# An adaLN transformer block on one core: setup joined with the main program, modulation products in column strips, rounding and sums of the weights moved

## The chip, the core and the metric

The kernel runs on one core of one Trainium2 chip. The metric is the device time of one execution in microseconds (us), here the median of three runs.

## What is computed

Four batches of 512 tokens with 512 features pass through one block: attention with low-rank queries and keys, then a feed-forward part whose three weight matrices are rounded to -1, 0 or 1.

```python
mod = (_silu(L0_c) @ L0_wmod).reshape(L0_c.shape[0], 6, 1, -1)
sa, ca, ga, sb, cb, gb = (mod[:, 0], mod[:, 1], mod[:, 2], mod[:, 3], mod[:, 4], mod[:, 5])
ga = (2 * (ga >= 0) - 1) * jnp.maximum(jnp.abs(ga), 0.25)      # gb in the same way
h = _layernorm(x, axis=-1) * (1 + ca) + sa
x = x + ga * attention(h)        # q = rms(h @ wq_a.T) @ wq_b.T, 32 heads, rotary part, causal softmax
h = _layernorm(x, axis=-1) * (1 + cb) + sb
x = x + gb * ffn(h)              # (gate(h) * up(h)) @ down
# gate, up, down: scale = mean(|w|); w -> round(clip(w / (scale + 1e-5), -1, 1)) * scale
```

## The kernel before, in words

The program is written engine by engine, with semaphores between the engines; nothing is scheduled by a compiler. It has two blocks. All engines leave the first (line 456) before any enters the second.

**The first block (L457 to L716) is the setup.** SP queues all loads in one order: the modulation matrix `wmod` in four pieces (`stage`, `stage_c`), the tokens of batch 0 (`x_sb`), the raw gate weights (`gate_raw`, 2752 KB), the two factors of the absorbed query weights (`wqn_t`, `wkn_t`), `wa_sb`, small constants, `up_raw`, `wq_sb`, and, after a wait, `down_raw` (L461 to L483). The tables `cos_t` and `sin_t` come last (L489, L490), since they share memory with `wkn_t`. TensorE forms the modulation as six products with four active columns each (L570, contraction in four steps), transposes rows of batch 0 (L329), builds the absorbed query weights (L599) and projects to the latents (L337). ScalarE sums the absolute values of each weight matrix in four instructions (L538); TensorE adds them over partitions (L577); VectorE makes thresholds (L633 to L646), rounds the gate weights in four pieces (L656, L658), computes norms and latents (L401 to L421), the low part of the keys (L429) and the first five pieces of the up weights (`ternary_up`, L439, L441).

**The second block is the main program.** Its lead-in for batch 0 follows the table `START`. A piece of kind X, Y makes queries (L1006) that VectorE multiplies by the rotary tables (L1262, four products) or ScalarE copies (L895); POOL adds them (L818, L821); SP spreads the sums over partitions with three DMAs (`raw<-st`, L739); ScalarE rounds them (`qh`, L904). D computes maxima of the scores by blocks (L1015, reduced at L1277), M transposes them (L1022), ScalarE copies them out (L911) and SP sends them into `qh` (L767). With these the scores (L1039 to L1041) can run. Then four batches of eight groups of four heads follow, in the fixed order of `PE_GROUP`: scores, exponentials (L917), maxima of the next group, sums (L1047), values (L1054). A group's weight product (kind G, L1147) is made in batch 0 only, and so is the rounding of the down weights, one eighth in each group (`ternary_down`, L1305). The feed-forward part of a batch overlaps the lead-in of the next.

```python
START = [("X", 0), ("Y", 0), ("D", 0), ("D", 1), ("X", 1), ("D", 2), ("D", 3), ("Y", 1), ("D", 4), ("M", 0)]
...
sums(0, gate_raw, 16)
act_rows(act, 0, 0, 4)
act_rows(act, 0, 1, 6)
act_latents(act, 0, 4)
```

Of the kernel before, what the change touches and what calls it, by code (L numbers as in the profile page):

```python
# [13 lines left out]
P = 128  # L14
# [54 lines left out]
START = [("X", 0), ("Y", 0), ("D", 0), ("D", 1), ("X", 1), ("D", 2), ("D", 3), ("Y", 1), ("D", 4), ("M", 0)]  # L69


def paired(order):

    out, n = [], 0
    for kind, i in order:
        out.append((kind, i, 6 - 2 * (n % 2), n))
        n += kind != "N"
    return out


def rows_of(ic):
    return min(P, I - ic * P)


def adaln_block(nc, x, wa, wqn, wkn, wqp, wv, wo, wg, wu, wd, qln, kvln, cT, wmod, cos, sin2, cost, sint, out, mod_dram):
# [21 lines left out]
    wkn_t, _ = place("wkn_t", (NOPE, H, KVR), at=top[0])  # L107
# [3 lines left out]
    st, e = place("st", (P, 5, S), at=top[0])  # L111
    below_u, _ = place("below_u", (P, S), BF16, at=e)
    mrow, _ = place("mrow", (B, 6, D))
    junk, e = place("junk", (P, IC * D // 4 // 2), at=top[0])
    below, _ = place("below", (P, 2, KC * I // 4), at=e)
# [10 lines left out]
    stage_c, _ = place("stage_c", (P, KC, 2 * D), at=top[0])  # L126
# [5 lines left out]
    wqn_t, _ = place("wqn_t", (NOPE, H, QR), at=top[0])  # L132
    ut_sb, _ = place("ut_sb", (P, TC, 2 * D))
    gm_sb, _ = place("gm_sb", (P, D))
    mod_a, _ = place("mod_a", (P, 2, KC))
    mod_c, _ = place("mod_c", (P, 2, KC))
    qnT, _ = place("qnT", (P, S))
# [23 lines left out]
    stage, _ = place("stage", (P, 2, KC, 2 * D), at=mid)  # L161
    h2_hi, e = place("h2_hi", (P, KC, S), F32R, at=mid)
# [8 lines left out]
    w_ones, e = place("w_ones", (P, P), at=e)  # L171
# [4 lines left out]
    c_t, ce_t, cs_t = small_c[:, 0:16], small_c[:, 16:32], small_c[:, 32:48]  # L176
# [8 lines left out]
    su_stage = [sem(f"su_stage{i}") for i in range(4)]  # L185
# [27 lines left out]
    su_pad = sem("su_pad")  # L213
    su_modall = sem("su_modall")
# [217 lines left out]
    def ternary_up(dve, ic, under):  # L432

        M = rows_of(ic)
        raw, w = (a[:, :, ic * P:ic * P + M] for a in (up_raw, up_w))
        under = under[:, 0:KC * M].rearrange("p (k m) -> p k m", k=KC)
        if ic >= 1:
            dve.wait_ge(up_tern, ic)
        dve.tensor_scalar(under, raw, bit[:, 22:23], None, ALU.is_lt).then_inc(up_below, 1)  # L439
        dve.wait_ge(up_below, ic + 1)  # L440
        dve.scalar_tensor_tensor(w, raw, bit[:, 19:20], under, ALU.is_gt, ALU.subtract).then_inc(up_tern, 1)  # L441
# [13 lines left out]

    with nc.Block() as block:  # L456
        @block.sync  # L457
        def _(sp):
            for s_ in from_one:
                sp.sem_inc(s_, ONE)  # L460
            sp.dma_start(c_t, cT).then_inc(su_c, 16)  # L461

            wmod_v = wmod.rearrange("(k p) n -> p k n", p=P)
            sp.dma_start(stage[:, 0, :, 0:D], wmod_v[:, :, 0:D]).then_inc(su_stage[0], 16)
            sp.dma_start(stage[:, 0, :, D:2 * D], wmod_v[:, :, D:2 * D]).then_inc(su_stage[1], 16)
            sp.dma_start(stage[:, 1], wmod_v[:, :, 2 * D:4 * D]).then_inc(su_stage[2], 16)
# [1010 lines left out]
```

## Time and profile before

| quantity | value |
|---|---|
| median of 3 runs | 1138.33 us (1137.15 to 1142.36) |
| the profiled execution | 1139.45 us |
| its span in the trace | 1137.7 us |
| TensorE (PE) busy | 1041.8 us, 92% of the span |
| VectorE (DVE), ScalarE (ACT), GpSimd (POOL) busy | 57%, 40%, 34% |
| first scores of batch 0 start (L1039) | 106.47 us |

Times in the trace count from the start of the span; the profiled execution takes 1.7 us more than its span. PE is matmul, PEld the loading of weights, SPq and ACTq a queue that issues a DMA. In the timeline one row is one instruction or a run of like ones (x6: six of them; a float32 product is counted twice), and in square brackets stands how long its engine was idle before it and who released it. The granted clock is TensorE's: 1.00 is 2.4 GHz, 0.50 is 1.2 GHz.

### The profile page before, as it was taken

Reading aid. Unit: us, or ns where it says so; the run is one execution under the profiler, and the core shown is the slowest. Engines: PE = TensorE matmul, PEld = TensorE weight load, DVE = VectorE, ACT = ScalarE, POOL = GpSimd, SP = SyncE. Lnnn points to the kernel's source line nnn. Section 1 sums busy time; section 2 is a strip of 40 time slices with the busy share of each in tenths; the row PEclk is TensorE's granted clock in tenths of the full one; section 3 lists DMA queues with packets and bytes.
Section 4 is the critical chain, followed back from the end, with each engine's and each line's share of the span. In section 5 each row is a group of like instructions: output and inputs, shape, how many; then the busy total and the mean of one; then the engine's idle time right before and its main releaser. Section 6 shows DMA issues by size and latency. Waiting matters only on the chain.

```text
span 1137.7 us, 18635 instructions
## 1 busy us (share of the span) xinstructions
PE 1041.8 (92%) x5894; PEld 689.4 (61%) x5894; DVE 646.8 (57%) x1921; ACT 456.8 (40%) x847; POOL 387.2 (34%) x436
## 2 busy tenths in 40 slices
PE   7736999999999999999999899999999999999897
PEld 1623555555777665665777565665777665664585
DVE  3743666674746566664736466664745566652522
ACT  0542545542331454552331455553322454551421
POOL 2002654630211555550211546451212555550101
PEclk9756999999999999999999999999999999999999
DMA  9932423330020421211020312121020421201000
GB/s 353 312 93 40 126 69 114 90 114 1 10 28 10 94 47 40 48 49 38 10 29 15 91 38 48 38 57 38 10 29 10 93 47 39 48 12 37 10 1 37
DMA packets 33018, 68.61 MB, mean 60 GB/s; under 512 B 4532, under 2 KB 7604, under 8 KB 31828
## 3 DMA queue, kind: packets, MB, share of 16 engines
q1 hardware_dynamic: 30616, 58.48, 20.4%
q10 hardware_dynamic: 2304, 8.91, 2.2%
q8 instruction: 51, 0.84, 0.3%
q14 instruction: 47, 0.39, 0.1%
HBM read 37.71 MB, written 4.24 MB: 37 GB/s over the span
## 4 chain that ended last, share of the span: by engine, by line
PE 46%; issue 13%; POOL 3%; ACT 2%; DMA 2%; DVE 2%; POOLq 0%; SPq 0%; ACTq 0%; DVEq 0%
PE ps L1200 7%; PE ps L1015 5%; PE ps L1039 5%; PE ps L1006 5%; PE ps L1040 5%; PE ps L1041 5%; PE ps L1054 4%; PE ps L1224 4%; PE ps L1047 3%; PE ps L1102 2%; DMA raw<-st 1%; POOL h_lo L708 1%; ACT pts L917 1%; POOL pts L837 1%; DMA qh<-mrow_sb 1%
## 5 line engine op out<-in xcount | busy, mean ns | idle before, releaser
L1277 DVE CUSTOM_DVE_ANT_0 ps<-ps,mask 128x512 f32<-128x512 f32 (+3 forms) x512 | 237.1, 522 | 139.0 <-PE ps L1015 132.8
L917 ACT ACTIVATE pts<-ps 128x512 f32<-128x512 f32 (+2 forms) x384 | 196.8, 524 | 119.9 <-PE ps L1041 112.3
L837 POOL TENSOR_SCALAR_AFFINE_SELECT pts<-pts 128x256 f32<-128x256 f32 x256 | 106.5, 433 | 234.2 <-ACT pts L917 234.2
L1039 PE MATMUL ps<-qh,k_hi 128*128 128x512 f32 (+2 forms) x384 | 174.3, 454 | 6.2 <-DMA qh<-mrow_sb 5.1
L828 POOL TENSOR_TENSOR ql<-raw,qh 96x1024 fp32r<-96x1024 f32 x64 | 152.6, 2387 | 32.8 <-ACT qh L904 32.7
L1040 PE MATMUL ps<-qh,k_lo 96*128 96x512 f32 (+2 forms) x384 | 138.9, 362 | 0.0
L1041 PE MATMUL ps<-ql,k_hi 96*128 96x512 f32 (+2 forms) x384 | 138.1, 360 | 0.0
L1015 PE MATMUL ps<-k_hi,qh 96*128 96x512 f32 (+3 forms) x512 | 119.2, 336 | 13.4 <-ACT qh L904 11.1
L1102 PE MATMUL ps<-g_sb,ut_sb 128*128 128x512 f32 x256 | 112.8, 594 | 2.6 <-DVE ut_sb L1295 2.6
L1015 PEld LDWEIGHTS ps<-k_hi,qh 96*128 96x128 f32 x512 | 86.8, 191 | 43.0 <-issue 25.3
L1006 PE MATMUL ps<-qnT,wq_sb 128*128 128x512 f32 x192 | 104.0, 632 | 9.1 <-PEq L456 5.5
L818 POOL TENSOR_TENSOR st<-st 128x512 f32<-128x512 f32 x32 | 41.1, 1285 | 184.6 <-DVE st L1262 162.1
L1047 PE MATMUL ps<-pts,ones 128*32 128x512 f32 (+3 forms) x1024 | 86.3, 440 | 17.8 <-POOL pts L837 17.8
L1039 PEld LDWEIGHTS ps<-qh,k_hi 128*128 128x128 f32 x384 | 73.2, 191 | 37.9 <-issue 11.5
L1040 PEld LDWEIGHTS ps<-qh,k_lo 96*128 96x128 f32 x384 | 74.0, 193 | 23.2 <-issue 17.0
L1377 DVE TENSOR_TENSOR inter<-ps,gcopy 128x512 f32<-128x512 f32 (+1 forms) x44 | 30.4, 690 | 99.2 <-PE ps L1200 46.7
L1200 PE MATMUL ps<-h_hi,gate_w 128*128 128x512 f32 (+2 forms) x208 | 74.8, 370 | 9.4 <-POOL h_lo L708 2.4
L1102 PEld LDWEIGHTS ps<-g_sb,ut_sb 128*128 128x128 f32 x256 | 47.5, 190 | 57.6 <-issue 54.1
L1041 PEld LDWEIGHTS ps<-ql,k_hi 96*128 96x128 f32 x384 | 73.8, 192 | 8.6
L1224 PE MATMUL ps<-down_w,i_hi 128*128 128x512 f32 (+1 forms) x176 | 71.2, 405 | 6.0 <-DVE i_lo L1382 6.0
L1054 PE MATMUL ps<-pts,kt_sb 128*32 128x512 f32 (+3 forms) x1024 | 75.4, 435 | 0.0
L904 ACT ACTIVATE qh<-raw 96x1024 fp32r<-96x1024 f32 x64 | 66.7, 1048 | 19.3 <-DMA raw<-st 19.3
(153 smaller groups left out, 1554.4 us busy)
## 6 DMA issues: line engine op xcount, KB each, us to landing
raw<-st SPq DMA_DIRECT2D x96, 256.0 KB, 4.2
wo_g<-wo ACTq DMA_DIRECT2D x8, 1024.0 KB, 4.5
x_sb<-x SPq DMA_DIRECT2D x4, 1024.0 KB, 5.6
x_res<-x SPq DMA_DIRECT2D x4, 1024.0 KB, 5.2
out<-ut_sb SPq DMA_DIRECT2D x16, 256.0 KB, 2.0
gate_raw<-wg SPq DMA_DIRECT2D x1, 2752.0 KB, 23.8
up_raw<-wu SPq DMA_DIRECT2D x1, 2752.0 KB, 13.6
down_raw<-wd SPq DMA_DIRECT2D x1, 2560.0 KB, 16.9
```

The lines of the kernel that those rows point to most:

```text
L828: pool.tensor_tensor(ql[0:QD, h, :], raw[g % 2][0:QD, h, :], qh[0:QD, h, :].bitcast(F32), ALU.subtract).then_inc(lo_done, 1)
L917: act.activation(p_of(kc, h0, nh), ps_of(kc, nh, i % 3), ACT.Exp, scale=SCALE).then_inc(e_done, 1)
L1006: pe.matmul(ps[:, bank, :], wq_sb[:, w * P:(w + 1) * P], qnT[:], start=True, stop=True).then_inc(qx_ps, 1)
L1015: m = pe.matmul(ps[:, bank, off:off + n], qh[0:QD, h, qc * P:(qc + 1) * P], k_hi[0:QD, 0:n], start=True, stop=True)
L1039: pe.matmul(o, k_hi[:, k], qh[:, h0:h0 + nh, kc * P:], start=True, stop=False)
L1040: pe.matmul(o, k_lo[0:QD, k], qh[0:QD, h0:h0 + nh, kc * P:], start=False, stop=False)
L1041: pe.matmul(o, k_hi[0:QD, k], ql[0:QD, h0:h0 + nh, kc * P:], start=False, stop=True).then_inc(s_done, 1)
L1047: m = pe.matmul(ps[h * KVR:(h + 1) * KVR, SUM_BANK, kc * P:], ones[:], p_of(kc, h, 1)[:, 0, :], start=(kc == 0), stop=(kc == TC - 1))
L1054: m = pe.matmul(ps[h * KVR:(h + 1) * KVR, AV_BANK, kc * P:], kt_sb[:, kc, 0:KVR], p_of(kc, h, 1)[:, 0, :], start=(kc == 0), stop=(kc == TC ...
L1102: m = pe.matmul(ps[:, OUT_BANK[t], :], ut_sb[:, t, g * P:(g + 1) * P], g_sb[:, g, :], start=(g == 0), stop=(g == G - 1))
L1200: m = pe.matmul(ps[0:M, bank, cols], w[:, k, ic * P:ic * P + M], a[:, k, cols], start=(k == 0 and i == 0), stop=(k == KC - 1 and i == 1))
L1277: dve.tensor_tensor_reduce(ps[:, bank, off:off + n], ps[:, bank, off:off + n], mask[:, S - n:S], 1.0, NEG, ALU.add, ALU.max, mt[:, h * TC ...
```

## The change

There is one block. The setup code follows the definitions of the main program, and the engines enter the batches without meeting. The table `START` now has further kinds: g rounds a quarter of the gate weights, s sums a quarter of a weight matrix (1 is down, 2 is up), W is a third of the modulation product, Q the last eighth-block of absorbed query weights, H the rounding of the first queries, B a weight sum over partitions, R the transposes of the second half of the modulation, G the gates `ga`, `gb`. `TAKERS` are the kinds that take a pair of banks.

```diff
-START = [("X", 0), ("Y", 0), ("D", 0), ("D", 1), ("X", 1), ("D", 2), ("D", 3), ("Y", 1), ("D", 4), ("M", 0)]
+START = [("g", 0), ("X", 0), ("s", (1, 0)), ("Y", 0), ("g", 1), ("W", 1), ("s", (1, 1)), ("g", 2), ("Q", 3), ("s", (1, 2)),
+         ("g", 3), ("s", (1, 3)), ("H", 0), ("D", 0), ("D", 1), ("X", 1), ("s", (2, 0)), ("D", 2), ("s", (2, 1)),
+         ("D", 3), ("Y", 1), ("s", (2, 2)), ("D", 4), ("s", (2, 3)), ("M", 0), ("B", 1), ("W", 2), ("R", 1), ("G", 0),
+         ("B", 2)]
+TAKERS = "FTXYDM"
...
-            sums(0, gate_raw, 16)
             act_rows(act, 0, 0, 4)
             act_rows(act, 0, 1, 6)
+            sums(0, 0)
+            sums(0, 1)
             act_latents(act, 0, 4)
+            sums(0, 2)
+            sums(0, 3)
...
+                if kind == "s":
+                    sums(*i)
+                elif kind == "Q":
+                    queries(1)
+                    act.wait_ge(su_modps, 2)
+                    load_g(0)
+                elif kind == "H":
                     for p in range(2):
                         high(0, 0, p)
+                elif kind == "W" and i == 2:
+                    act.wait_ge(su_modps, 3)
+                    act.activation(mrow_c[:], ps[:, 1, :], ACT.Copy).then_inc(su_modsb, 1)
...
+            def modulation(i):
+                pe.wait_ge(su_stage[i], 16)
+                src = (stage[:, 0], stage[:, 1], stage_c[:])[i]
+                for k in range(KC):
+                    for n, j in enumerate(((0, 1), (0, 2), (3, 1))[i]):
+                        m = pe.matmul(ps[j * KVR:(j + 1) * KVR, min(i, 1), :], cs_pad[:, k, :],
+                                      src[:, k, n * D:(n + 1) * D], start=(k == 0), stop=(k == KC - 1))
+                m.then_inc(su_modps, 1)
...
+            pe.wait_ge(su_bit, 11)
             batches(pe, batch)
...
+                    elif first:
+                        for ic in range(UP_FIRST)[slice(0, 2) if g == G - 2 else slice(2, UP_FIRST)]:
+                            ternary_up(dve, ic, below_u)
...
+            def gates():
+                dve.wait_ge(su_modsb, 2)
+                rows, size = mrow_c[0:2 * KVR, :], r0[0:2 * KVR, :]
+                dve.scalar_tensor_tensor(size, rows, -1.0, rows, ALU.mult, ALU.max).then_inc(su_gate, 1)
```

`cs_pad` holds the silu of `c` in 32 columns for each contraction step, of which four are used and the rest are zero, so a modulation product fills a strip of 32 partitions of a bank. Two strips are written by one `modulation(i)`. The result goes out in one copy (`mrow_a` by ScalarE, `mrow_c` by ScalarE) where before six copies of four rows were made by VectorE (L628).

**SP, the order of the loads.** Before, each row is one DMA:

```order
L461 DMA small_c<-cT 128x16
L464 DMA stage<-wmod 128x4x512
L465 DMA stage<-wmod 128x4x512
L466 DMA stage<-wmod 128x4x1024
L467 DMA x_sb<-x 128x4x512
L468 DMA stage_c<-wmod 128x4x1024
L469 DMA gate_raw<-wg 128x4x1376
L470 DMA wqn_t<-wqn 64x4096
L471 DMA wkn_t<-wkn 64x1024
L472 DMA wa_sb<-wa 128x4x224
...
L477 DMA up_raw<-wu 128x4x1376
L478 DMA wq_sb<-wqp 128x8x256
```

and with the change:

```order
L566 DMA x_sb<-x 128x4x512
L567 DMA stage<-wmod 128x4x1024
L568 DMA wqn_t<-wqn 64x4096
L569 DMA wkn_t<-wkn 64x1024
L570 DMA wa_sb<-wa 128x4x224
...
L575 DMA wq_sb<-wqp 128x8x256
L576 DMA cos_t<-cost 128x512
L577 DMA sin_t<-sint 128x512
L578 DMA gate_raw<-wg 128x4x1376
L579 DMA stage<-wmod 128x4x1024
L581 DMA down_raw<-wd 128x10x512 [waits su_pad]
...
L497 DMA raw_89<-st 32x4x512 [waits rsum]
```

The tokens and the first third of `wmod` come first, the factors, constants and tables stand ahead of the gate weights, and the first spread of the queries (`raw<-st`) stands behind the down weights. Behind the three spreads follow `up_raw` and, after a wait for the absorbed query weights, `stage_c`; then the spreads of group 1 and the rows of maxima.

**ACT (ScalarE), from the rows of batch 0 to the rounding of the first queries.** `h` is the modulated input, `qa_sb` the latents, `k_hi` the keys. Before:

```order
L538 ACTIVATE junk,bit<-gate_raw 128x1376 [waits su_w0]
L538 ACTIVATE junk,bit<-gate_raw 128x1376 [waits su_sum] x3
L356 ACTIVATE h_99<-ps,mod_a 128x512 [waits tra_done,moda_done]
...
L361 ACTIVATE qa_sb<-ps 128x896 [waits qa_ps]
L544 ACTIVATE wq_sb<-ps 128x4x32 [waits su_wqps]
...
L538 ACTIVATE junk,bit<-up_raw 128x1376 [waits su_sum,su_w1]
L538 ACTIVATE junk,bit<-up_raw 128x1376 [waits su_sum] x3
...
L369 ACTIVATE k_hi<-ps 96x512 [waits lat_tr]
L538 ACTIVATE junk,bit<-down_raw 128x1408 [waits su_sum,su_w2]
...
L904 ACTIVATE qh<-raw_89 96x1024 [waits raw_in0] x2
```

and with the change:

```order
L362 ACTIVATE h_99<-ps,mod_a 128x512 [waits tra_done] x3
L819 ACTIVATE junk,bit<-gate_raw 128x1376 [waits su_w0]
L819 ACTIVATE junk,bit<-gate_raw 128x1376 [waits su_sum]
L367 ACTIVATE qa_sb<-ps 128x896 [waits qa_ps]
L819 ACTIVATE junk,bit<-gate_raw 128x1376 [waits su_sum] x2
...
L375 ACTIVATE k_hi<-ps 96x512 [waits lat_tr]
L819 ACTIVATE junk,bit<-down_raw 128x1408 [waits su_sum,su_w1]
L712 ACTIVATE st<-ps 128x512 [waits qx_ps]
L819 ACTIVATE junk,bit<-down_raw 128x1408 [waits su_sum]
L825 ACTIVATE wq_sb<-ps 128x4x32 [waits su_wqps]
...
L819 ACTIVATE junk,bit<-down_raw 128x1408 [waits su_sum] x2
L721 ACTIVATE qh<-raw_89 96x1024 [waits raw_in0] x2
```

Two of the four sums over the gate weights stand ahead of the latents' copy, two behind it; the sums over down are spread between the steps of the first queries, and the sums over up stand behind the first `qh`.

**PE (TensorE), from the last maxima of the lead-in to the first scores.** `mt` are the maxima. Before:

```order
L1015 MATMUL ps<-k_hi,qh 128x256 x2
L1022 MATMUL ps<-ident,mt 8x128 [waits d_red,abs_done]
L1022 MATMUL ps<-ident,mt 8x128 [waits d_red]
L1006 MATMUL ps<-qnT,wq_sb 128x512 [waits abs_done,mrow_done,in_done]
L1039 MATMUL ps<-qh,k_hi 128x512 [waits stair_done,lo_done,m_in0]
```

and with the change:

```order
L875 MATMUL ps<-k_hi,qh 128x256 x2
L882 MATMUL ps<-ident,mt 8x128 [waits d_red,abs_done]
L882 MATMUL ps<-ident,mt 8x128 [waits d_red]
L1125 MATMUL ps<-bit,ones 32x4 [waits su_sum]
...
L1117 MATMUL ps<-stage_c,cs_pad 32x512 [waits su_stage2]
L1117 MATMUL ps<-stage_c,cs_pad 32x512 x7
L1174 MATMUL ps<-ident,mrow_c 128x128 [waits su_wqsb,su_modsb]
...
L1125 MATMUL ps<-bit,ones 32x4 [waits su_sum,su_bit]
...
L866 MATMUL ps<-qnT,wq_sb 128x512 [waits mrow_done,abs_done,in_done,su_bit]
L899 MATMUL ps<-qh,k_hi 128x512 [waits stair_done,lo_done,m_in0]
```

Between the transposed maxima and the first scores there now stand two weight sums, the last third of the modulation with its transposes, and the wait for `su_bit` 11, the first step of VectorE's last thresholds, which stands behind `gates()` on VectorE.

Inside the batches the order is as before on all engines, but for `ternary_up` of pieces 0 to 4 in groups 6 and 7 of batch 0, and waits on setup work in group 0 and ahead of the first gate product. The loop over batches 1 and 2 is unchanged.

## Rows read from the trace of the kernel before

**Rows 1.** Busy time by stage; columns: engines' busy us (instructions), granted clock, DMA share, GB/s

```profile
core 0: us, PE busy (x) PEld busy (x) DVE busy (x) ACT busy (x) POOL busy (x), PEclk, DMA share, GB/s
37.00:73.60 36.60, 23.47 (x110) 22.02 (x111) 26.95 (x77) 17.83 (x32) 0.00 (x0) 0.59 0.56 210
73.60:106.50 32.90, 15.53 (x33) 7.63 (x33) 12.46 (x40) 5.26 (x8) 9.64 (x6) 0.66 0.42 82
106.50:340.00 233.50, 220.90 (x1335) 140.90 (x1336) 146.85 (x433) 103.78 (x195) 89.48 (x98) 0.98 0.25 68
```

**Rows 2.** Timeline, setup: start, duration, engine, line, [idle time before, releaser]

```profile
7.52 15.93 PE L570 MATMUL ps<-stage,small_c 128*4 128x512 f32 x32 [7.52 <-DMA stage<-wmod]
...
30.48 1.35 ACT L538 ACTIVATE junk<-gate_raw 128x1376 bf16<-128x1376 f32 x1 [27.26 <-DMA gate_raw<-wg]
...
31.96 1.35 ACT L538 ACTIVATE junk<-gate_raw 128x1376 bf16<-128x1376 f32 x1
...
37.23 3.62 PE L599 MATMUL ps<-wkn_t,wqn_t 64*128 64x32 f32 x16 [3.03 <-DMA wkn_t<-wkn]
```

**Rows 3.** Timeline, SP issuing the up weights

```profile
33.02 0.71 SPq L477 DMA_DIRECT2D up_raw<-wu  x1
```

**Rows 4.** DMA issues of the first 110 us: KB each, us from issue to landing

```profile
up_raw<-wu SPq DMA_DIRECT2D x1, 2752.0 KB, 13.6
```

**Rows 5.** Timeline, from the latents to the first keys

```profile
42.16 0.94 DVE L656 TENSOR_SCALAR below<-gate_raw,bit 128x1376 f32<-128x1376 f32 x1
...
44.70 0.93 DVE L656 TENSOR_SCALAR below<-gate_raw,bit 128x1376 f32<-128x1376 f32 x1
...
49.80 0.92 ACT L361 ACTIVATE qa_sb<-ps 128x896 f32<-128x896 f32 x1 [10.78 <-PE ps L337]
...
51.70 1.11 ACT L544 ACTIVATE wq_sb<-ps 128x128 f32<-128x128 f32 x4 [0.98 <-PE ps L599]
...
52.30 0.28 DVE L401 CUSTOM_DVE_ANT_0 qtok<-qa_sb 128x128 f32<-128x128 f32 x1
...
58.92 1.12 PE L344 MATMUL ps<-ident,qtok 128*128 128x128 f32 x4 [4.83 <-DVE kt_sb L421]
...
61.55 0.69 DVE L429 TENSOR_TENSOR k_lo<-ps,k_hi 96x512 fp32r<-96x512 f32 x1 [2.69 <-ACT k_hi L369]
```

**Rows 6.** Timeline, first queries of batch 0 to the first maxima

```profile
73.43 0.39 ACTq L887 DMA_DIRECT2D wo_g<-wo  x1
...
73.60 4.25 PE L1006 MATMUL ps<-qnT,wq_sb 128*128 128x512 f32 x6 [5.51 <-PEq L456]
...
75.75 0.69 DVE L1262 TENSOR_TENSOR st<-ps,cos_t 128x512 f32<-128x512 f32 x1 [2.85 <-PE ps L1006]
...
77.89 0.60 ACT L895 ACTIVATE st<-ps 128x512 f32<-128x512 f32 x1 [3.20 <-PE ps L1006]
...
79.03 1.26 POOL L821 TENSOR_TENSOR st<-st 128x512 f32<-128x512 f32 x1
...
87.28 2.00 ACT L904 ACTIVATE qh<-raw 96x1024 fp32r<-96x1024 f32 x2 [8.80 <-DMA raw<-st]
...
88.48 2.15 PE L1015 MATMUL ps<-k_hi,qh 96*128 96x512 f32 x6 [10.63 <-ACT qh L904]
```

**Rows 7.** Timeline, last maxima to the first scores

```profile
102.18 1.10 PE L1006 MATMUL ps<-qnT,wq_sb 128*128 128x512 f32 x2 [0.40 <-issue]
...
106.47 0.80 PE L1039 MATMUL ps<-qh,k_hi 128*128 128x512 f32 x1 [3.19 <-DMA qh<-mrow_sb]
```

**Rows 8.** Timeline, four products of 32 columns in one bank

```profile
112.58 1.07 PE L1147 MATMUL ps<-wo_g,wv_g 128*32 128x512 f32 x8
```

**Rows 9.** Groups of instructions by line, first 110 us: busy, mean ns

```profile
L441 DVE SCALAR_TENSOR_TENSOR up_w<-up_raw,bit,below 128x512 fp32r<-128x512 f32 x5 | 3.8, 751 | 0.2
```

**Rows 10.** Timeline, VectorE and TensorE in the last two groups of batch 0

```profile
237.19 0.70 DVE L1277 CUSTOM_DVE_ANT_0 ps<-ps,mask 128x512 f32<-128x512 f32 x1 [4.93 <-PE ps L1015]
...
274.68 0.70 DVE L1285 TENSOR_TENSOR ps<-ps,r 128x512 f32<-128x512 f32 x1 [13.81 <-ACT r L928]
...
275.41 1.09 PE L329 MATMUL ps<-ident,xn_b 128*128 128x128 f32 x8
```

More of the change, by code:

```diff
@@ L184, in adaln_block @@
     su_w = [sem(f"su_w{i}") for i in range(3)]
-    su_stage = [sem(f"su_stage{i}") for i in range(4)]
+    su_stage = [sem(f"su_stage{i}") for i in range(3)]
     su_const = sem("su_const")
@@ new lines, in queries @@
+            def queries(i):
+                act.wait_ge(su_wqps, i + 1)
+                for g in range(4):
+                    m = act.activation(wq_sb[:, (4 * i + g) * QW:(4 * i + g) * QW + P].rearrange("p (c h) -> p h c", h=HG),
+                                       ps[:, 3 - i, g * P:(g + 1) * P].rearrange("p (h c) -> p h c", h=HG), ACT.Copy)
+                m.then_inc(su_wqsb, 1)
+            act.wait_ge(su_c, 16)
+            act.activation(ce_t, c_t, ACT.Exp, scale=-1.0).then_inc(su_exp, 1)
@@ L1130, in batch @@
                                 pe.wait_ge(yp_done, ONE + b * TC)
+                            elif first and g == 0 and i == 1:
+                                pe.wait_ge(su_modall, 3)
                             elif 5 <= i < 8:
@@ new lines, in _ @@
+            pe.wait_ge(su_silu, 3)
+            modulation(0)
+            pe.wait_ge(su_id, 4)
+            pe.wait_ge(su_one, 2)
+            pe_rows(pe, 0, 0, 4)
+            pe.wait_ge(su_modsb, 1)
+            for k in range(KC):
+                m = pe.transpose(ps[:, 2, k * 2 * KVR:(k + 1) * 2 * KVR], mrow_a[0:2 * KVR, k * P:(k + 1) * P],
+                                 ident[0:2 * KVR, 0:2 * KVR])
+            m.then_inc(su_mt, 1)
+            pe_rows(pe, 0, 1, 6)
+            pe.wait_ge(su_qk, 32)
@@ L1250, in _ @@
-                piece(0, kind, i, pair)
+                if kind == "W":
+                    modulation(i)
+                elif kind == "Q":
+                    absorb(i)
+                elif kind == "B":
+                    if i == 2:
+                        pe.wait_ge(su_bit, 6)
+                    weight_sum(i)
+                elif kind == "R":
+                    pe.wait_ge(su_modsb, 2)
+                    pe.wait_ge(su_wqsb, 2)
+                    for k in range(KC):
+                        m = pe.transpose(ps[:, 3, k * P:(k + 1) * P], mrow_c[:, k * P:(k + 1) * P], ident[:])
+                    m.then_inc(su_mt, 1)
+                elif kind in TAKERS:
+                    if n == 1:
+                        pe.wait_ge(kl_done, 1)
+                    if n >= 2:
+                        free(0, *took[n - 2])
+                    piece(0, kind, i, pair)
@@ L1409, in _ @@
+            shifts, statistics, root, rows, norms, latents = dve_projections(dve, 0)
+            statistics()
+            root()
+            rows()
+            shift_scale(0, ps[:, 2, 0:2 * KC * KVR].rearrange("p (k j c) -> p j k c", k=KC, j=2)[:, :, :, 0:B])
+            dve.wait_ge(su_modall, 2)
+            shifts()
+            norms()
+            dve.wait_ge(su_const, 64)
+            latents()
+            thresholds(0)
+            dve_key_low(dve, 0, 4)
             dve.wait_ge(tab_in, 32)
+            dve.wait_ge(su_id, 4)
@@ L1412, in _ @@
+            dve.wait_ge(su_bit, 15)
             batches(dve, batch)
```

419 lines of the change are left out of this document (178 added, 241 removed).

## The prediction

> **What bounds the kernel now.** I read the busy time by stage first, then the timeline of the stages where TensorE starves. In batch 0 and the start of the next, TensorE is the limit: 220.9 of 233.5 us busy behind the first scores [rows 1]. Before them it is not: 23.5 of 36.6 us and 15.5 of 32.9 us, with a mean granted clock of 0.59 and 0.66. So the first scores, at 106.47 us [rows 7], are where a full pipeline begins, and what the setup saves ahead of them comes off the end, as long as the batches behind lose nothing. The rest, 1137.7 - 106.5 = 1031 us, keeps its order but for about 6 us of VectorE work that moves into it. The sum is therefore made on the chain to the first scores. In it now: the gate weights land at 30.48 and ScalarE's sums wait for them [rows 2]; VectorE rounds gate weights from 42.16 and so takes the latents, copied at 49.80, only at 52.30 [rows 5]; the first queries run at 73.60, released by the end of the first block [rows 6]; then come rotary products, POOL, spread, rounding and maxima, until the row of maxima lands at 106.47.
>
> **Loads.** From 7.52 (8 + 1024 KB landed) to 30.48 (9928 KB) the queue moved 8896 KB in 22.96 us, 387 KB/us [rows 2]. The two factors, 1280 KB, took 37.23 - 30.48 = 6.75 us. The up weights landed at 33.02 + 13.6 = 46.6 [rows 3, 4]; at 387 KB/us their 2752 KB took 7.1 and began at 39.5, so `wa` and the constants took 2.3. In the new order: tokens at 7.5, 2048 KB of `stage` at 12.8, factors 19.6, `wa` and constants 21.9, `wq_sb` (1024 KB) 24.5, tables (512 KB) 25.8, gate weights 32.9. They land 2.4 us later than now. The second third of `wmod` and down follow by about 46.
>
> **Up to the keys.** TensorE can form the first strips from 12.8. Even at today's pace of 16 products in 15.93 us [rows 2] the eight are done by 20.8, and the latents' products by some 34. That is not the bound: ScalarE has two gate sums ahead of the latents' copy. They start at 32.9 and take 2 x 1.48 (31.96 - 30.48) = 3.0, so 35.9; the copy 0.9, 36.8. Norms and latents on VectorE: 58.92 - 52.30 = 6.6, 43.4. Transposes and keys: 61.55 - 58.92 = 2.6 [rows 5], 46.0; `k_lo` 0.7, 46.7. The other two gate sums (3.0) and the copies of absorbed weights (1.1) lie under the norms.
>
> **First queries.** VectorE now rounds a quarter of the gate weights first, 44.70 - 42.16 = 2.5 [rows 5]: 49.2. The query product can start 0.7 ahead of the keys, at 45.3, and has its first result after 75.75 - 73.60 = 2.15, at 47.5; so this quarter costs 1.7. From the first rotary product to POOL's end it takes 80.29 (79.03 + 1.26) - 75.75 = 4.5, so 53.7, and the spread reaches ScalarE after 87.28 - 80.29 = 7.0 [rows 6]: 60.7. ScalarE has its own list by then. On TensorE the third query is done at 45.3 + 4.25 = 49.6; the second modulation third takes 4.0 if two strips share the time (see below), the last absorbed products 2.7, between 3.6 at half clock (the x16 in [rows 2], run at 0.50 to 0.6) and half of it: 56.3. ScalarE then copies them, 1.1 [rows 5], issues two DMAs, 0.8 (0.39 for one [rows 6]), and makes two down sums, 3.0: 61.2. So its list ends last, by 0.5. The maxima start 88.48 - 87.28 = 1.2 later, 62.4. Three more gate quarters on VectorE (7.6 us) end by 59.4, hidden; if the spread came earlier than that, they would stand in its way.
>
> **Maxima to scores.** The maxima and their transposes take (102.18 - 0.40) - 88.48 = 13.3 [rows 6, 7], to 75.7; TensorE and VectorE have the same work there. The up sums fit between ScalarE's copies: the up weights, issued behind the third spread at 54.5, land by about 68 behind it and beside 1 MB of group weights, two sums end by 71, and the Y copy comes at 73. Then TensorE makes a weight sum, 0.6, and the last modulation third, whose price is not in the trace. Four products of 32 columns in one bank take 1.07 us together [rows 8], one full-width product 15.93/16 = 1.0 [rows 2]; so strips share time. Four steps of two strips then are 4.0 at full clock and 5.7 at the pace of the first queries (4.25/3 each, [rows 6]); without sharing, twice that. TensorE comes out of a sparse stretch, so I take 5.0, nearer the second: 81.3. ScalarE's copy 0.8 (0.60 as in [rows 6], and its wait), transposes 0.5, scales on VectorE 0.6: 83.2. `gates()`: four operations of 64x512, each between 0.4 and the 0.75 of such an operation at 128x512 [rows 9]; I take 2.5: 85.7. The threshold's first step 0.2, the query product 1.1 [rows 7]: **scores at 87.0**. The row of maxima no longer ends last: it landed 4.7 behind the transposes and would be there at 80.4. What is late next is this tail of 11.3 us, against 4.7 today; it eats 6.6 us of what the front saves.
>
> Row 8 shows no idle time ahead of it although a full-width product precedes it. The page TensorEngine Tiling of the Trainium skill (Key Properties) says that a change of the tiling mode drains TensorE, and that speaks against strips put between full-width products. By the rule, with the excess of that row over one full-width product, 0.07, for each of some seven changes on the path, the result would be 0.5 later, 1119.3.
>
> **What goes into the batches.** Five up pieces of 1.3 us (0.75 for the larger half of one [rows 9]) on VectorE. Two stand ahead of the maxima of group 6, where VectorE idles 4.93 us [rows 10]: hidden. Three stand in group 7 ahead of the statistics of batch 1; VectorE idles 13.81 us behind these, and TensorE takes their rows only at 275.41: hidden. Without that idle time the five would cost up to 6.5. SP waits until the gates are in memory (two small DMAs, about 4 us) before it serves group 2; its spreads then wait for POOL anyway. ScalarE's second table load and the meeting of the engines are off the new chain.
>
> **The sum.** 106.5 - 87.0 = 19.5 off. Profiled, 1139.45 - 19.5 = 1120.0; the median of the runs shown is 1.1 lower, so 1138.33 - 19.5 = **1118.8**.
>
> **Rivals.**
> (1) *Strips do not share the time.* The second third costs 4 more, all of it on ScalarE's list ahead of the first `qh`; the last costs 4 to 6 more ahead of the scores. 8 to 10 in all: 1127 to 1129. Against it stands [rows 8]; for it, that here only two strips alternate, and padded ones.
> (2) *Loads become the bound.* Up, `stage_c` and the first group weights (5.9 MB) are issued from 54.5 on, and `stage_c` is needed at 76.3; by the rate of [rows 2] all is in by 73. With the spreads in the same queue that slack of 3 us may be gone: 2 to 6 more, 1121 to 1125.
> (3) *More is saved.* TensorE has its full clock in the lead-in (mean 0.66 now) and in the first scores: 1 in the last third, 3 in maxima and scores, 1 in the gates: 1113 to 1115.
> (4) *No change.* The scores start earlier, but batch 0 gives 14 us or more back through a wait in its first groups. The setup semaphores waited for there are met by 87. 1133 to 1139.
> (5) *Slower.* One mechanism: the clock behind the first scores. It was granted 0.59 on average over 36.6 us in which TensorE was 64% busy [rows 1]. If the new tail, bursts with waits, left it at 1.2 GHz when batch 0 starts, each us of its 220.9 us of work would cost another; at 25 us of such work the kernel is 0.5% slower, and with 45 it gives 1164. Against it: the mean behind the first scores is 0.98 today, out of a lead-in as sparse.
> (6) *It does not do what it says*: the rows of order show the moves on every engine, so this has no chance of its own.
>
> **Chances.** Forecast (1115 to 1123) 0.6, (1) 0.13, (2) 0.09, (3) 0.1, (4) 0.05, (5) 0.03. The range takes in (1), (2) and (3) and leaves out (4) and (5): 1112 to 1130. A measurement of this kernel can tell about 0.5%, 5.7 us, from no change. Faster 0.92, same 0.05, slower 0.03.
>
> **What would show it.** Right: the first gate sum near 33, released by its load; the latents' copy near 36, behind the second sum; the first `qh` near 61; the last transpose of maxima near 76; scores near 87, released by VectorE or TensorE's own work and not by the row of maxima; busy shares as before behind that. Wrong: the second modulation third taking 7 us or more (1); the load of `stage_c` as releaser of the last third (2); scores near 87 but a total above 1125, which puts the loss in batch 0 (4, 5).

## The result and the profile after

The changed kernel takes 1120.68 us (median of 4 runs, 1120.15 to 1121.54), the kernel before 1138.80 beside it (1137.15 to 1142.36): a ratio of 0.9838, 95% interval 0.9813 to 0.9862. The profiled execution took 1120.79 us, its span is 1119.1. In a second measurement, the run "same_again" below, the same kernel took 1118.53, beside 1137.56 for the kernel before: the ratio is again 0.9836. So the change is faster by 1.6% in both, 18 to 19 us.

First the busy time by stage of the kernel after, columns as in [rows 1]; the last stretch begins at the first scores and is as long as the one there.

```profile
7.50:45.00 37.50, 23.52 (x133) 17.86 (x133) 13.80 (x72) 11.55 (x20) 1.89 (x1) 0.85 1.01 345
45.00:85.00 40.00, 26.78 (x101) 12.07 (x101) 28.35 (x65) 16.94 (x28) 10.29 (x6) 0.76 0.68 191
85.00:318.50 233.50, 220.69 (x1331) 140.49 (x1330) 152.62 (x443) 102.99 (x194) 88.25 (x97) 0.98 0.26 70
```

Behind the first scores TensorE is as busy as before (220.7 us against 220.9 in [rows 1]), at the same mean granted clock of 0.98. VectorE has 5.8 us more, about what the five up pieces take. The saving is in front, and the next fence shows its chain: the timeline of the kernel after, in the order in which the prediction goes through it.

```profile
32.23 1.35 ACT L819 ACTIVATE junk<-gate_raw 128x1376 bf16<-128x1376 f32 x1 [8.78 <-DMA gate_raw<-wg]
35.06 0.90 ACT L367 ACTIVATE qa_sb<-ps 128x896 f32<-128x896 f32 x1
42.92 1.11 PE L350 MATMUL ps<-ident,qtok 128*128 128x128 f32 x4 [3.82 <-DVE kt_sb L427]
45.55 0.69 DVE L435 TENSOR_TENSOR k_lo<-ps,k_hi 96x512 fp32r<-96x512 f32 x1 [2.05 <-ACT k_hi L375]
46.16 0.92 DVE L1371 TENSOR_SCALAR below<-gate_raw,bit 128x1376 f32<-128x1376 f32 x1
48.69 0.68 DVE L1194 TENSOR_TENSOR st<-ps,cos_t 128x512 f32<-128x512 f32 x1
44.97 4.01 PE L866 MATMUL ps<-qnT,wq_sb 128*128 128x512 f32 x6
48.91 3.63 PE L1117 MATMUL ps<-stage,cs_pad 128*32 128x512 f32 x16
51.95 1.90 POOL L610 TENSOR_TENSOR st<-st 128x512 f32<-128x512 f32 x1
60.21 2.00 ACT L721 ACTIVATE qh<-raw 96x1024 fp32r<-96x1024 f32 x2 [1.76 <-DMA raw<-st]
61.41 2.15 PE L875 MATMUL ps<-k_hi,qh 96*128 96x512 f32 x6 [6.98 <-ACT qh L721]
69.71 1.35 ACT L819 ACTIVATE junk<-up_raw 128x1376 bf16<-128x1376 f32 x1 [7.50 <-DMA up_raw<-wu]
74.64 0.38 PE L882 MATMUL ps<-ident,mt 128*8 128x128 f32 x1 [1.10 <-DVE mt L1209]
75.22 5.04 PE L1117 MATMUL ps<-stage_c,cs_pad 128*32 128x512 f32 x16
80.31 0.60 ACT L855 ACTIVATE mrow_c<-ps 128x512 f32<-128x512 f32 x1 [4.08 <-PE ps L1117]
81.96 0.68 DVE L1387 SCALAR_TENSOR_TENSOR r<-mrow_c 64x512 f32<-64x512 f32 x1
84.19 0.15 DVE L1347 TENSOR_REDUCE bit<-ps 128x1 f32<-128x4 f32 x1
84.39 1.57 PE L866 MATMUL ps<-qnT,wq_sb 128*128 128x512 f32 x2 [2.60 <-DVE bit L1347]
84.97 1.42 PE L899 MATMUL ps<-qh,k_hi 128*128 128x512 f32 x1
```

The reader sees the gate load as releaser of the first sum, the latents' copy right behind the second one, and at the end the threshold (`bit`), 2.6 us waited for, instead of the row of maxima in [rows 7]. The scores start at 84.97 us, 21.50 ahead of [rows 7]. One row stands against the prediction: the first `qh` waited 1.76 us for the spread, so ScalarE's own list had ended at 58.45, ahead of it.

The span is only 18.6 us shorter, so part of the 21.5 was given back. The table takes the start of the first products of sums of a group (L907 after, L1047 before) in both traces, in us.

| mark | before | after | ahead by |
|---|---|---|---|
| batch 0, group 0 | 120.07 | 98.54 | 21.53 |
| batch 0, group 6 | 240.07 | 218.46 | 21.61 |
| batch 0, group 7 | 270.96 | 250.59 | 20.37 |
| batch 1, group 0 | 389.95 | 371.41 | 18.54 |
| batch 2, group 0 | 647.92 | 629.24 | 18.68 |
| batch 3, last group | 1039.15 | 1020.42 | 18.73 |

The loss sits at two places. At both TensorE has a gap that the kernel before has too, and here runs at half clock behind it. The timeline of TensorE in the kernel after, at the second one, where a full-width piece of 0.40 us takes 0.63 for a while:

```profile
336.74 0.50 PE L1062 MATMUL ps<-h_hi,gate_w 128*128 128x512 f32 x1 [1.92 <-DVE mt L1209]
337.08 0.40 PE L1062 MATMUL ps<-h_lo,gate_w 128*128 128x512 f32 x1
...
337.97 0.63 PE L1062 MATMUL ps<-h_hi,gate_w 128*128 128x512 f32 x1
...
340.95 0.39 PE L1062 MATMUL ps<-h_lo,up_w 128*128 128x512 f32 x1
```

Two theories for it: the granted clock, which falls or not whatever the kernel; or the five up pieces, of which two stand in group 6 and three in group 7.

### The profile page after: what moved, and what is told of

Same layout as the page of the kernel before. It is cut to its first block, busy times and chain, and to the rows that moved or that the text cites. A ratio compares the mean times of both kernels' runs of the same rounds, so it can differ in the third digit from the quotient of the medians.

```text
span 1119.1 us, 18636 instructions
## 1 busy us (share of the span) xinstructions
PE 1030.2 (92%) x5904; PEld 684.5 (61%) x5904; DVE 642.2 (57%) x1917; ACT 456.4 (41%) x848; POOL 387.9 (35%) x436
## 3 DMA queue, kind: packets, MB, share of 16 engines
q1 hardware_dynamic: 30096, 58.45, 21.0%
## 4 chain that ended last, share of the span: by engine, by line
PE 47%; issue 14%; POOL 3%; ACT 2%; DMA 2%; DVE 2%; SPq 0%; POOLq 0%; ACTq 0%; DVEq 0%
PE ps L1062 7%; PE ps L875 5%; PE ps L899 5%; PE ps L866 5%; PE ps L900 5%; PE ps L901 5%; PE ps L914 4%; PE ps L1089 4%; PE ps L907 3%; PE ps L962 2%; DMA raw<-st 1%; POOL h_lo L466 1%; ACT pts L734 1%; POOL pts L626 1%; DMA qh<-mrow_sb 1%
## 5 line engine op out<-in xcount | busy, mean ns | idle before, releaser
L907 PE MATMUL ps<-pts,ones 128*32 128x512 f32 (+3 forms) x1024 | 86.3, 440 | 17.5 <-POOL pts L626 17.5
L1062 PE MATMUL ps<-h_hi,gate_w 128*128 128x512 f32 (+2 forms) x208 | 75.3, 372 | 9.6 <-DVE st L1194 2.5
L1062 PE MATMUL ps<-h_lo,gate_w 128*128 128x512 f32 (+2 forms) x208 | 73.4, 363 | 0.0
```

The costliest lines, as they stand in the source:

```text
L907: m = pe.matmul(ps[h * KVR:(h + 1) * KVR, SUM_BANK, kc * P:], ones[:], p_of(kc, h, 1)[:, 0, :], start=(kc == 0), stop=(kc == TC - 1))
L1062: m = pe.matmul(ps[0:M, bank, cols], w[:, k, ic * P:ic * P + M], a[:, k, cols], start=(k == 0 and i == 0), stop=(k == KC - 1 and i == 1))
```

## The experiments

Each kernel is the changed one with one edit. "Ahead" is the lead over the trace of the kernel before, once at the first sums of batch 0 (the later stretches of half clock are left out) and once at the last group (they are in it). Ratios are to the kernel before on the same chip: 1137.56 us for same_again and the three rows behind it, 1138.60 for the last four. Totals of the two chips are therefore compared by their ratios, where 0.0010 is 1.1 us.

| run | us, median | ratio | first scores | ahead, first sums | ahead, last group |
|---|---|---|---|---|---|
| same_again | 1118.53 | 0.9836 [0.9823, 0.9850] | 85.27 | 21.36 | 22.19 |
| serial_strips | 1119.79 | 0.9845 [0.9832, 0.9857] | 87.60 | 18.42 | 18.20 |
| gate_load_first | 1117.03 | 0.9820 [0.9807, 0.9833] | 81.81 | 24.70 | 21.30 |
| threshold_first | 1114.90 | 0.9805 [0.9790, 0.9820] | 83.86 | 24.20 | 25.78 |
| four_sums_ahead | 1122.36 | 0.9857 [0.9835, 0.9879] | 88.94 | 17.60 | 17.42 |
| gate_quarter_behind | 1116.93 | 0.9807 [0.9788, 0.9825] | 82.88 | 24.01 | 26.78 |
| ups_front | 1119.42 | 0.9821 [0.9802, 0.9839] | 86.42 | 20.08 | 19.83 |
| combo | 1109.62 | 0.9747 [0.9730, 0.9763] | 79.83 | 28.22 | 29.94 |

**The same kernel again**, no edit.

> The changed kernel unaltered, to see what repeats. My theory of the 2.9 us between the 21.5 us won at the first scores and the 18.6 us won at the end: they are stretches in which TensorE runs at 1.2 GHz behind a gap of 1.9 us (at 231 and at 338 us in the first profile), and how long such a stretch lasts varies from run to run. Expected: first scores within 0.5 us of the first profile, total within 1 us of 1120.7, and stretches of half clock in batch 0 of another length or at other places. Rival: VectorE's up pieces in group 7 or the order of the setup cause them; then they stand at the same places with the same lengths.

The front is the same within 0.3 us. The total, 1118.53, is 2.2 below the 1120.7 of the first measurement, where 1 was expected; the kernel before was 1.2 faster beside it too, and the ratios agree. Behind the front the trace is unlike the first one. TensorE of same_again at the two places:

```profile
229.24 1.07 PE L1009 MATMUL ps<-wo_g,wv_g 128*32 128x512 f32 x8 [1.86 <-DVE ut_sb L1227]
...
334.26 0.50 PE L1062 MATMUL ps<-h_hi,gate_w 128*128 128x512 f32 x1 [1.92 <-DVE mt L1209]
334.59 0.39 PE L1062 MATMUL ps<-h_lo,gate_w 128*128 128x512 f32 x1
334.82 0.39 PE L1062 MATMUL ps<-h_hi,gate_w 128*128 128x512 f32 x1
```

The gaps are as long, 1.86 and 1.92 us, but all pieces behind them take 0.39 to 0.40, and four products of 32 columns take 1.07 instead of 1.94 in the first trace. With the same program the lead at the end is 22.2 instead of 18.7. So a loss of 2.8 us at these two places is not fixed to the program. Here are the windows of 4 us behind both gaps, of the kernel after and then of same_again, the granted clock third from the end:

```profile
229.00:233.00 4.00, 4.00 (x15) 2.34 (x16) 3.82 (x7) 0.49 (x1) 0.00 (x0) 0.50 0.83 262
336.70:340.70 4.00, 3.96 (x11) 3.18 (x12) 2.32 (x4) 0.60 (x1) 2.20 (x2) 0.60 0.00 0
```

```profile
229.20:233.20 4.00, 3.96 (x24) 2.88 (x25) 3.82 (x7) 1.89 (x4) 0.95 (x2) 1.00 0.71 262
334.30:338.30 4.00, 4.00 (x17) 3.26 (x18) 2.24 (x4) 0.60 (x1) 2.28 (x2) 1.00 0.00 0
```

The mean granted clock in the 4 us behind three gaps (group 7, the one at L1062, and the start of batch 2; from the windows view) goes with the lead won or lost after the first sums:

| trace | group 7 | L1062 | batch 2 | lead after the first sums |
|---|---|---|---|---|
| before | 0.58 | 1.00 | 0.69 | |
| after | 0.50 | 0.60 | 0.65 | -2.8 |
| gate_load_first | 0.50 | 0.59 | 0.60 | -3.4 |
| serial_strips | 0.60 | 1.00 | 0.64 | -0.2 |
| four_sums_ahead | 0.58 | 1.00 | 0.66 | -0.2 |
| ups_front | 0.57 | 1.00 | 0.68 | -0.2 |
| same_again | 1.00 | 1.00 | 0.68 | +0.8 |
| threshold_first | 0.57 | 1.00 | 1.00 | +1.6 |
| combo | 0.57 | 1.00 | 1.00 | +1.7 |
| gate_quarter_behind | 1.00 | 1.00 | 1.00 | +2.8 |

The page TensorE: Matmul & The Clock Gate of the Trainium skill (Part 1) says that the moment of the clock's change shifts between runs of the same kernel, since what watches TensorE runs free of the kernel's start; this table agrees. A single trace therefore can't place a loss of 3 us, and edits of this size are read at the first sums and at the rows between.

Two things the clock does not explain. One is small and steady: in the feed-forward of batch 0 TensorE waits 1.74 us for VectorE's rotary products (`st`) in all nine traces with the change, and 1.39 before, and in the seven of them with full clock at L1062 the lead falls by 0.25 to 0.36 between group 7 and batch 1. The other is in the medians. They are 18.1 and 19.0 us below the kernel before, not 21.4, so about 2.5 us of what the front wins does not reach them. Part of that lies in the yardstick: the traced execution of the kernel before took 1139.45 us, 0.7 to 1.9 more than its medians (1138.80, 1137.56). It is its only trace, so whether the rest is a cost of the change or a slow front in that one trace is not shown.

**The strips one after the other.** The two loops of the modulation product change places, so that each strip's four steps run behind each other.

```diff
-                for k in range(KC):
-                    for n, j in enumerate(((0, 1), (0, 2), (3, 1))[i]):
+                for n, j in enumerate(((0, 1), (0, 2), (3, 1))[i]):
+                    for k in range(KC):
```

> The two strips of a modulation third one after the other instead of in turns (the two loops swapped), so neighbours in the queue go to the same strip. If strips in turns share the time, a third takes about 7.2 us at full clock instead of 3.63, the last one 8.6 or more instead of 5.04. The first is hidden behind the gate load; the second makes ScalarE's list end at about 62 instead of 58.5, 1.9 us behind the spread; the third comes in full ahead of the scores, 3.6 to 5. Sum 5.5 to 7 more: 1126 to 1128, first scores at 91. Rival: strips share nothing and the products are short for another reason; then no change, 1120.7.

TensorE of serial_strips, and then its busy time over the second third, the granted clock third from the end:

```profile
47.22 2.11 PE L866 MATMUL ps<-qnT,wq_sb 128*128 128x512 f32 x4
49.26 5.37 PE L1117 MATMUL ps<-stage,cs_pad 128*32 128x512 f32 x16
...
75.72 6.67 PE L1117 MATMUL ps<-stage_c,cs_pad 128*32 128x512 f32 x16
```

```profile
49.30:54.60 5.30, 5.30 (x18) 1.33 (x17) 5.26 (x6) 1.96 (x3) 3.12 (x2) 1.00 0.18 44
```

At full clock the second third takes 5.37 us one after the other and 3.63 side by side, so alternating strips share time: 0.45 us a product against 0.67. The page TensorEngine Tiling (Array Packing) of the Trainium skill (Key Properties) says that tiles work independently, and the trace agrees in so far as alternating is cheaper. It does not tell whether the gain is work of two strips at once or a wait that neighbouring products to one and the same strip have between them. But my price for the rival, twice the time, was too high: 0.67 is already less than the 1.05 of a full-width product in the row above (2.11 / 2). The whole edit costs 2.9 us at the first sums, where 5.5 to 7 were expected here and 8 to 10 in the prediction's rival (1). The total was expected at 1126 to 1128 and came at 1119.79; it can't be told apart from same_again, since the intervals overlap.

**The gate weights earlier in the queue**, ahead of `wq_sb` and the tables.

```diff
+            sp.dma_start(gate_raw[:], wg.rearrange("(k p) n -> p k n", p=P)).then_inc(su_w[0], 16)
             sp.dma_start(wq_sb[:].rearrange("p (g a n) -> p g a n", g=G, a=3)[:, :, 1:3, :], wqp).then_inc(su_wqp, 16)
             sp.dma_start(cos_t[:], cost).then_inc(tab_in, 16)
             sp.dma_start(sin_t[:], sint).then_inc(tab_in, 16)
-            sp.dma_start(gate_raw[:], wg.rearrange("(k p) n -> p k n", p=P)).then_inc(su_w[0], 16)
```

> Only the order of the loads: the gate weights ahead of wq_sb and the two tables. If the gate load through ScalarE's two sums bounds the latents' copy, it lands at about 28.3 instead of 32.2; then TensorE's latents products (done at 31.5) end last, the copy starts 3.5 us earlier, and so do first qh and first scores: 1117.2. Rival: the chain is not what bounds the first scores (down weights, spreads or the up load do): 0 to 1 us.

```profile
29.03 1.35 ACT L819 ACTIVATE junk<-gate_raw 128x1376 bf16<-128x1376 f32 x1 [5.20 <-DMA gate_raw<-wg]
...
31.86 0.91 ACT L367 ACTIVATE qa_sb<-ps 128x896 f32<-128x896 f32 x1
...
57.02 2.00 ACT L721 ACTIVATE qh<-raw 96x1024 fp32r<-96x1024 f32 x2 [1.77 <-DMA raw<-st]
```

In these rows of ScalarE in gate_load_first, the sum, the copy and the first `qh` are each 3.2 us earlier, and so are the scores. The landing of the gate weights sets the front, us for us. It was expected 0.7 earlier, at 28.3, and the sums, not TensorE's products, still end last ahead of the copy. The total does not show the gain clearly: 1117.03 is 1.5 below same_again where 3.5 was expected, with overlapping intervals, and its trace has half clock behind all three gaps of the table above.

**All four gate sums ahead of the latents' copy.** The call of `act_latents` stands behind the fourth sum.

```diff
-            act_latents(act, 0, 4)
...
+            act_latents(act, 0, 4)
```

> ScalarE makes all four gate sums ahead of the latents' copy instead of two, nothing else moves. Theory (the chain to the first scores runs from the landing of the gate weights through ScalarE's sums to the latents' copy, with no slack): two sums of 1.48 us more on the chain, so the copy near 38.0 instead of 35.06, the first query's rotation 2.7 to 3.0 later than 48.69, the first scores near 87.9, the total 2.5 to 3 us above the unchanged kernel on the same chip. Rival (slack of 2 us or more stands between the latents and the first qh, because the spread or ScalarE's list would end last anyway): the copy is as late, but the first qh moves by under 1 us and the total stays within 1 us.

ScalarE in four_sums_ahead:

```profile
38.22 0.90 ACT L367 ACTIVATE qa_sb<-ps 128x896 f32<-128x896 f32 x1
...
63.38 1.06 ACT L721 ACTIVATE qh<-raw 96x1024 fp32r<-96x1024 f32 x1 [1.10 <-DMA raw<-st]
```

The copy is 3.2 later, the first `qh` 3.2 later, the first scores 4.0 later. The theory holds from this side as well; of the last 0.8, 0.65 are the last modulation third, 5.69 us at a lower clock instead of 5.04. The total is 0.0021 above same_again in ratio, 2.4 us, as expected, but again with overlapping intervals.

**The first rotary products ahead of the first gate quarter.**

```diff
-START = [("g", 0), ("X", 0), ("s", (1, 0)), ("Y", 0), ("g", 1), ...
+START = [("X", 0), ("s", (1, 0)), ("Y", 0), ("g", 0), ("g", 1), ...
```

> VectorE takes the first query's rotary products before its first quarter of gate weights, nothing else moves. Theory (that quarter, 2.6 us from 46.16, stands on the chain and costs what is left of it once the first query product has its result at 47.0): first rotation at 47.2 instead of 48.69, POOL and the spread as much earlier, first qh at 58.7, first scores at 83.5 and the total 1.2 to 1.7 us below the unchanged kernel. Rival (the ScalarE list, which ended at 58.45, or the quarters now bunched ahead of the maxima take over): first qh earlier by 1.5 but the first maxima by less than 0.5, total within 0.5.

VectorE and ScalarE in gate_quarter_behind:

```profile
45.98 0.69 DVE L435 TENSOR_TENSOR k_lo<-ps,k_hi 96x512 fp32r<-96x512 f32 x1 [2.05 <-ACT k_hi L375]
47.58 0.69 DVE L1194 TENSOR_TENSOR st<-ps,cos_t 128x512 f32<-128x512 f32 x1 [0.91 <-PE ps L866]
...
59.12 2.00 ACT L721 ACTIVATE qh<-raw 96x1024 fp32r<-96x1024 f32 x2 [0.25 <-DMA raw<-st]
```

From `k_lo` to the first rotary product it takes 1.60 us here and 3.14 after: the quarter costs 1.5, where the prediction had 1.7. The wait of `qh` falls from 1.76 to 0.25 us, so this gain just fits ahead of ScalarE's list. The last modulation third fell into full clock here (3.63 us instead of 5.04 and 4.92), which is about half of the 2.6 that the lead at the first sums is above same_again. The total, 0.0029 lower in ratio or 3.3 us, where 1.2 to 1.7 was expected, has that luck and the batches' clock in it.

The rows around it show a cost that no step of the sum has. POOL's second addition (L610, `st<-st`) takes 1.26 us in the kernel before and some 1.90 in all nine traces with the change, where VectorE rounds a gate quarter beside it; the two parts of that quarter take 1.64 and 2.54 us there and 0.92 and 1.65 elsewhere. POOL's first addition, with less of the quarter beside it, keeps its 1.27.

**The last threshold ahead of the gates.** In `START` the order ("R", 1), ("G", 0), ("B", 2) becomes ("R", 1), ("B", 2), ("G", 0).

> Only the kinds G and B 2 at the end of the lead-in change places, so VectorE makes the last thresholds ahead of the gates, and TensorE's wait for their first step (2.60 us in the profile) shrinks to some 0.5. First scores 2.1 us earlier, at 83; total 1118.6. Rival: the row of maxima or the loads of SP are as late as TensorE, and nothing is gained; or the gates, now 0.9 us later, hold SP and group 2.

TensorE and VectorE in threshold_first:

```profile
83.09 0.15 DVE L1347 TENSOR_REDUCE bit<-ps 128x1 f32<-128x4 f32 x1
...
83.30 1.12 PE L866 MATMUL ps<-qnT,wq_sb 128*128 128x512 f32 x2 [0.38 <-DVE bit L1347]
...
83.72 0.67 DVE L1387 SCALAR_TENSOR_TENSOR r<-mrow_c 64x512 f32<-64x512 f32 x1
...
83.86 0.80 PE L899 MATMUL ps<-qh,k_hi 128*128 128x512 f32 x1
```

TensorE's wait falls from 2.60 to 0.38 us, and the first sums are 2.8 earlier than in same_again although the last third was 0.8 slower there (5.72): the first scores now run at full clock, 0.80 for a product that took 1.42. Half of the 2.8 is won behind the start of the first scores, by the clock. From the first scores to the first sums it takes 12.0 us in threshold_first and in combo, at a granted clock of 1.00, and 13.4 in same_again, at a mean of 0.88; in ups_front, with the old wait of 2.60, the first product took 0.80 too, but the clock fell behind it and the stretch took 13.6. The two traces with a wait of 0.38 us ahead of the scores kept full clock, and none of the seven with 2.60 did (means of 0.84 to 0.90); that the shorter wait is the reason is likely and not shown. The total, 1114.90, is 3.6 below same_again, where 2.1 was expected, and their intervals do not meet. `gates()` had been on the path for no reason of data; its result is used only by the residual additions. The rival of late gates is out: the lead stays at 24.2 through batch 0.

**The five up pieces in front.** They follow the last threshold instead of standing in groups 6 and 7.

```diff
-                    elif first:
-                        for ic in range(UP_FIRST)[slice(0, 2) if g == G - 2 else slice(2, UP_FIRST)]:
-                            ternary_up(dve, ic, below_u)
...
+            for ic in range(UP_FIRST):
+                ternary_up(dve, ic, below_u)
             batches(dve, batch)
```

> The five up pieces that the change put into groups 6 and 7 of batch 0 are done on VectorE behind the last threshold, ahead of batch 0. Theory (they cost nothing in groups 6 and 7; in front VectorE idles 5.09 us before the rotations of group 2, and the five take about 6.5): rotations of group 2 1.2 to 1.5 later, scores of group 0 unmoved, total 0 to 1.5 us above the unchanged kernel. Rival (the 2.9 us that the first profile lost behind group 6 belong to these pieces and not to the clock): the loss in group 7 goes away, total 1.5 us or more below the unchanged kernel, and the gain over the kernel before no longer shrinks from group 6 on.

VectorE in ups_front:

```profile
85.65 0.15 DVE L1344 TENSOR_REDUCE bit<-ps 128x1 f32<-128x4 f32 x1
...
92.18 0.75 DVE L447 SCALAR_TENSOR_TENSOR up_w<-up_raw,bit,below_u 128x512 fp32r<-128x512 f32 x1
92.84 0.68 DVE L1194 TENSOR_TENSOR st<-ps,cos_t 128x512 f32<-128x512 f32 x1
```

The rotations come 1.4 us later, counted from the last threshold's first step (7.19 against 5.80). The first sums do not: 14.34 us behind that step, 14.35 after. So the pieces cost nothing in front. Nor do they in groups 6 and 7: the lead is the same in group 7 as in group 6 here (20.07 and 20.09), as the rival says, but so it is in threshold_first (24.19 and 24.21), combo, four_sums_ahead and serial_strips, where the pieces stand in those groups. The rival is out by these rows and not by the total, which has a ratio 0.0015 below same_again, 1.7 us, with overlapping intervals.

The scores of group 0 were to stay where they were and came 1.2 us later than in same_again; up to the last threshold the program is the same, and the rows show why: the last modulation third took 5.93 us instead of 4.92. So a lead at the first sums can move by over 1 us by the clock alone.

**The three edits together**: gate load, threshold, gate quarter.

> Three edits together: the gate weights loaded ahead of wq_sb and the tables, the last threshold ahead of gates(), the first rotary products ahead of the first gate quarter. Theory (the three lie one behind the other on the chain: 3.2, 2.3 and 1.5 us): first scores 6 to 7 us earlier than in the unchanged kernel, near 78 to 79, total 5 to 7 us below it, 1111 to 1114, the fastest of all. Rival (ScalarE's own list or the landing of the up weights, 69.7 in the unchanged kernel with the queue's end not moved by the reordering, ends last): first scores near 81, no more than the best single edit, total 1115.

ScalarE and TensorE in combo:

```profile
54.46 1.38 ACT L819 ACTIVATE junk<-down_raw 128x1408 bf16<-128x1408 f32 x1
55.74 0.19 ACT L819 ACTIVATION_READ_ACCUMULATOR junk<-down_raw 128x1 f32 x1
56.01 2.00 ACT L721 ACTIVATE qh<-raw 96x1024 fp32r<-96x1024 f32 x2
...
71.63 5.72 PE L1117 MATMUL ps<-stage_c,cs_pad 128*32 128x512 f32 x16
```

It is the fastest kernel of the case, 1109.62 us, and its interval lies apart from that of all others. The lead at the first sums is 28.2, 6.9 more than in same_again; the sum of the three was 7.0. The total was expected at 1111 to 1114 and is lower, and by the ratios it is 10.1 us below same_again. The clock through the first scores and the batches is in that; how much of it repeats is not shown. The first `qh` has no idle time ahead of it: here ScalarE's own list does end last, so a further gain in front would have to shorten that list.

## Why the prediction held, and where it did not

- **Total.** 1118.8 was forecast, 1120.68 and 1118.53 were measured. Two errors of opposite sign stand behind it, so its closeness is in part luck: the front saved 21.5 instead of 19.5, and of that some 2.5 to 3 is missing at the end, in the first trace by half-clock stretches, in the medians for a reason that is open in part.
- **Loads.** The gate weights were said to land at 32.9 and did at 32.2. The up weights came at 69.7 instead of 68. The load of `stage_c` was issued at 55.17 and took 20.0 us by the table of DMAs, so it landed at 75.2 and not by 73; the product started at 75.22 with no idle time shown. Rival (2) was not the releaser, but its slack of 3 us was used up.
- **Latents, keys, gate quarter, POOL.** 43.4, 46.0, 49.2 and 53.7 were said; 42.92, 45.55, 48.69 and 53.85 came. POOL's hit is luck: from the first rotary product to its end it took 5.2 us instead of 4.5, the addition beside the gate quarter, and the chain was 0.5 early. From there the spread took 6.4 instead of 7.0.
- **The missed step: "ScalarE has its own list by then ... So its list ends last, by 0.5."** The list ended at 58.45 instead of 61.2, and the spread was last, at 60.2. The terms that were mis-sized are the second modulation third, 3.63 us where I took 4.0, and the absorbed products behind it, 1.97 where I took 2.7: TensorE had its full clock there (1.00 in the window from 48.9), which rival (3) had named. So the products ended at 54.4 instead of 56.3, and ScalarE's part behind them took 4.0 instead of 4.9, since its two DMA issues lie beside the copies.
- **Strips.** Row and rival were told apart by serial_strips. The prediction's comparison rested on a misread row: the products of [rows 2] at 1.0 us have four columns (128*4) and are not full-width ones. A full-width product took 1.05 in serial_strips, so its conclusion stands. The last third took 5.04 us for 5.0; over the traces it went from 3.63 at full clock (gate_quarter_behind) to 5.93 at a mean of 0.60 (ups_front), where 4.0 and 5.7 were the bounds. The drain by the page TensorEngine Tiling (Array Packing), Key Properties, would have put the result later. The second third starts at 48.91, as the row ahead ends (44.97 + 4.01), and the absorbed products follow at 52.47 with no idle time; the scores came early. No row shows such a cost here; what may hide in modelled ends no run shows.
- **The tail.** 11.3 us from the last transposes to the scores were said. From 75.02 (74.64 + 0.38) to 84.97 it is 9.95. `gates()` took 2.2 for 2.5. The query product and the scores behind it overlap: 0.6 between their starts, where I had put 1.1.
- **Batches.** "Lose nothing" holds for the up pieces, by same_again, threshold_first and ups_front. It misses a steady 0.3 us in the feed-forward of batch 0, and by the medians some 2.5 us are missing, of which the slow trace of the kernel before explains a part.
- **Rival (5)**, a half clock through batch 0: the mean stayed at 0.98. Half-clock stretches exist, up to some 4 us each.

What stays open is what decides whether a gap of 1.9 us is followed by a half-clock stretch, and where the medians lose what the front wins. Filling the gaps with work was not tried.

## What to carry to other kernels

Follow the front by its chain and ask of each step on it whether data or only the written order puts it there: three moves of one line each gave another 6.9 us here. Price products at both clock levels (here 3.63 and 5.93 us for the same group), and take the two as bounds. The tail behind a removed wait has to be costed like new code. Before a loss of some microseconds behind an edit is explained, profile the same kernel twice, and the kernel before it too: here a lead against its one trace and the lead of the medians differ by over 2 us.

## What the runs showed of the hardware

- Eight float32 products of 512 columns into two alternating strips of 32 took 3.63 us at a granted clock of 1.00, in eight traces to the digit, and 5.72 at a mean of 0.62; in one strip after the other 5.37 at 1.00.
- The first such group, at 13.3 us in the setup, took 5.28, 5.39, 5.85 and up to 6.39 us, while the windows view says 1.00 for the clock. Either something else slows it there, or the clock shown ahead of the first change isn't the true one. Loads ran beside it (a DMA share of 0.90 to 1.00), but in gate_quarter_behind the last third took 3.63 beside a share of 1.09, which speaks for the second.
- An addition on POOL (128x512) and a rounding on VectorE (128x1376) both took longer where they ran together: some 1.90 us instead of 1.26, and 2.54 instead of 1.65, in nine traces of nine. Spans on POOL are rough, but the chain behind it was later by the same 0.6.
- SP's queue can be held for microseconds by a single issue, and it goes by the place in the queue and not by the size of the load. The second `down_raw` load (192 KB) held it 6.44 us and `sin_sb` 6.53. The gate weights (2752 KB) took 0.43 to issue in the changed kernel and 2.92 in gate_load_first, in the place where `wq_sb` (1024 KB) had taken 2.90. No run here tells what that costs.
